# U's head blocks through a padded DRAM row instead of TensorE, keys and queries staged by ScalarE, new values opened by a transpose

### What is the reference?

```python
def step(carry, xs):
    W_t, W_avg = carry
    ...
    Ui = inv @ (Vi - Bi @ W_t)
    W_new = W_t + KiT @ Ui
    ...
    W_avg_new = coef1 * W_avg + coef2 * W_t + KiT @ (Ui * w_i)
    ...
    O_i = Qi @ W_avg * a + Qi @ W_t * c + T_mat * (Qi @ KiT) @ Ui
    return ((W_new, W_avg_new), O_i)
...
o = o * jax.lax.rsqrt(jnp.mean(o * o, axis=-1, keepdims=True) + 1e-06) * rms_w
return o.reshape(B, L, D) @ Wout.T + bout
```

### What was edited?

U no longer passes through TensorE and DVE. The sync engine writes each row of U into a DRAM row that is four times as long, its four blocks of 32 values 128 apart with zeros between, and reads the row back four times, each read shifted by 96 columns, so that block a of the row lands in columns 32a of its own 32 partitions of UX and the rest is zero. UF and UX have two buffers. ScalarE stages keys and queries: eight operations a quarter (four copies of 32 partitions of K into a KX that is zeroed once, four scaled copies of Q). The output matmuls read UX and write PSUM with heads of 8 columns at a stride. The new values begin with a transpose of X instead of a product with minus the identity; the sign is put into the output weights. The output's squares are kept in ST. The order of all work is another, and loads and stores have places in it. Declarations that only follow from this are left out below.

```diff
@@ -52,6 +52,14 @@
+PAD = 4 * P
+def landed(n, j, each=16):
+    return n.at(NJ // 2 * each, (j // 2 + 1) * each + 16)
@@ the order (places of each kind of work, in steps of 167 before and 177 after; cut)
...
-        u0=(179, 203, 248, 287),
-        u1=(187, 221, 260, 302),
-        S=(186, 216, 250, 303),
-        usum=(191, 202, 251, 297),
-        rep=(195, 229, 266, 309),
-        stage=(137, 196, 207, 285),
-        O=(200, 244, 281, 313),
+        blocks=(180, 206, 277, 338),
+        stage=(234, 246, 279, 362),
+        u0=(225, 244, 282, 319),
+        u1=(231, 259, 292, 336),
+        S=(226, 266, 341, 354),
+        usum=(232, 236, 290, 335),
+        rep=(242, 276, 322, 347),
+        spread=(245, 294, 339, 359),
+        O=(256, 298, 345, 364),
+        load=(15,),
+        store=(642,),
...
@@ -245,14 +256,14 @@
-        UF = sb("UF", P)
+        UF = sb("UF", 2, P)
-        UX = sb("UX", GB, P)
+        UX = sb("UX", 2, GB, P)
-        osq = UX.rearrange("p b d -> p (b d)")
+        osq = ST.rearrange("p b g t -> p (b g t)")
@@ -284,6 +295,10 @@
...
+        u_rows = nc.dram_tensor("u_rows", (2, P, PAD), F32).ap()
...
@@ -358,27 +373,63 @@
             sp.dma_start(w_all[:, :], weights).then_inc(weight_in, 16)
             sp.dma_start(whole[:, SPLIT["wproj"]:], split[:, SPLIT["wproj"]:]).then_inc(split_in, 16)
+            sp.wait_ge(cleared, 1)
+            for k in range(2):
+                sp.dma_start(u_rows[k], KTb[:, k].rearrange("p b t -> p (b t)")).then_inc(zeroed, 16)
+
             def load(n, u):
+                if isinstance(n.t, int) and n.t + n.c == 0:
+                    return
                 sp.wait_ge(xn_ready, done(n.at(1, -2)))
+                plain(sp)
                 sp.wait_ge(xb_ready, done(n.at(1, -2)))
+                plain(sp)
                 sp.dma_start(xin[:, u], x[n.at(1)]).then_inc(x_in[u], 16)
             def store(n, u):
                 sp.wait_ge(y_ready, done(n.at(NJ, NJ - 1)))
+                plain(sp)
                 sp.dma_start(out[n.at(1)], x1[:, u]).then_inc(y_out[u], 16)
-
-            load(Step(0, 1), 1)
-            load(Step(0, 2), 0)
-            with sp.Fori(2, STEPS - 3, 2) as t:
-                for u in range(2):
-                    load(Step(t, u + 1), 1 - u)
-                    store(Step(t, u).back(2), u)
-            load(Step(0, STEPS - 1), 1)
-            for n in range(STEPS - 4, STEPS):
-                store(Step(0, n), n % 2)
+            def keep_u(n, j):
+
+                if j == 0 and isinstance(n.t, int) and n.t + n.c == 0:
+                    sp.wait_ge(zeroed, 32)
+                sp.wait_ge(u_summed, done(n.at(2 * NJ, 2 * j)))
+                plain(sp)
+                sp.wait_ge(ux_in[j % 2], landed(n, j - 2, 64))
+                plain(sp)
+                sp.dma_start(u_rows[j % 2].rearrange("p (a c) -> p a c", a=4)[:, :, 0:CT],
+                             UF[:, j % 2, :].rearrange("p (a c) -> p a c", a=4)).then_inc(u_out[j % 2], 16)
+
+            def spread_u(n, j):
+
+                sp.wait_ge(u_out[j % 2], landed(n, j))
+                plain(sp)
+                sp.wait_ge(o_ps, done(n.at(NJ, j - 2)))
+                plain(sp)
+                rows = u_rows[j % 2].rearrange("(b s) c -> s b c", b=GB)
+                for a in range(4):
+                    sp.dma_start(UX[CT * a:CT * (a + 1), j % 2],
+                                 rows[:, :, (P - CT) * a:(P - CT) * a + P]).then_inc(ux_in[j % 2], 16)
+
+            def body(n, s, items):
+                for lag, item in items:
+                    kind, j = item[0], item[1]
+                    m, sm = n.back(lag), (s - lag) % SEGS
+                    u = sm % 2
+                    if kind == "load":
+                        load(m, u)
+                    elif kind == "store":
+                        store(m, u)
+                    elif kind == "rep":
+                        keep_u(m, j)
+                    elif kind == "spread":
+                        spread_u(m, j)
+
+            steps(sp, body)
             for s in y_out:
                 sp.wait_ge(s, 16 * (STEPS // 2 + 1))
@@ -444,7 +495,7 @@
                     pe.wait_ge(o_sb, done(n.at(NJ, j - 1)))
                 else:
                     pe.wait_ge(x1_ready, done(n.at(1, -1)))
-                pe.wait_ge(q_staged, done(n.at(NJ, j)))
+                pe.wait_ge(blocks_sb, done(n.at(NJ, j)))
                 for b in range(GB):
                     mm = pe.matmul(ps_b[:, b * P:(b + 1) * P], KX[:, j % 2, b].rearrange("p h t -> p (h t)"),
                                    QX[:, j % 2, b].rearrange("p g t -> p (g t)"), start=True, stop=True)
@@ -458,8 +509,7 @@
                     pe.wait_ge(kt_sb, done(n.at(NJ, j)))
                 pe.wait_ge(w_sb, done(n.at(2 * NJ, c - 1)))
                 fresh = s == 0 and c == 0
-                mm = pe.matmul(ps_a[:, 0:P], X[:, v, 0, j, :], minus_ident, start=True, stop=fresh,
-                               skip_group_check=True)
+                mm = pe.transpose(ps_a[:, 0:P], X[:, v, 0, j, :], ident)
                 if not fresh:
                     for b in range(GB):
                         r = slice(CT * b, CT * (b + 1))
@@ -484,15 +534,10 @@
                     pe.wait_ge(w_sb, done(n.at(2 * NJ, -1)))
                 add_states(ps_w, j, Uh[:, h, :], s == 0 and j == 0 and h == 0).then_inc(w_ps, 1)
-            def replicate(n, j):
-                pe.wait_ge(u_summed, done(n.at(2 * NJ, 2 * j)))
+            def outputs(n, s, v, j):
+                pe.wait_ge(q_staged, done(n.at(NJ, j)))
                 pe.wait_ge(s_sb, done(n.at(NJ, j)))
-                for b in range(GB):
-                    mm = pe.matmul(ps_b[:, b * P:(b + 1) * P], repsel[:, b, :], UF[:, :], start=True, stop=True)
-                mm.then_inc(rep_ps, 1)
-
-            def outputs(n, s, v, j):
-                pe.wait_ge(ux_sb, done(n.at(NJ, j)))
+                pe.wait_ge(ux_in[j % 2], landed(n, j, 64))
                 pe.wait_ge(z_sb, done(n.at(NJ, j - 1)))
                 fresh = s == 0 and j == 0
                 rows = [slice(CT * b, CT * (b + 1)) for b in range(GB)]
@@ -504,8 +549,9 @@
                         pe.matmul(ps_b[r, 0:P], QZ[:, j % 2, b, :], Zm[:, j % 2, b, :], start=False, stop=False,
                                   skip_group_check=True)
                 for g in range(4):
+                    heads = lambda ap: ap.rearrange("p (a g c) -> p g a c", a=4, g=4)[:, g]
                     for b, r in enumerate(rows):
-                        mm = pe.matmul(ps_b[r, 32 * g:32 * g + 32], ST[:, b, g, :], UX[:, b, 32 * g:32 * g + 32],
+                        mm = pe.matmul(heads(ps_b[r, 0:P]), ST[:, b, g, :], heads(UX[:, j % 2, b, :]),
                                        start=fresh and g == 0, stop=g == 3, skip_group_check=True)
                 mm.then_inc(o_ps, 1)
@@ -665,6 +710,17 @@
                     ins = act.activation(sq[:, :, TOK * b:TOK * (b + 1)], norm.rearrange("p (x t) -> p x t", x=2), ACT.Copy,
                                          scale=batchmask[:, b:b + 1])
                 ins.then_inc(inverse_spread, 1)
+
+            def blocks(n, u, j):
+
+                act.wait_ge(units, done(n.at(2, 1)))
+                act.wait_ge(s_ps, done(n.at(NJ, j - 2)))
+                Kj, Qj = (t[:, u, j, :].rearrange("p (b t) -> p b t", b=GB) for t in (K, Q))
+                for h in range(4):
+                    r = slice(32 * h, 32 * h + 32)
+                    act.copy(KX[r, j % 2, :, h, :], Kj[r])
+                    ins = act.activation(QX[:, j % 2, :, h, :], Qj, ACT.Copy, scale=headmask[:, CT * h:CT * h + 1])
+                ins.then_inc(blocks_sb, 1)
             def keys(n, j):
                 act.wait_ge(k_ps, done(n.at(NJ, j)))
@@ -785,7 +844,7 @@
                 if part == 0:
                     dve.wait_ge(const_in, 16)
                     dve.wait_ge(weight_in, 32)
-                    dve.tensor_scalar(wout_s[:, :], wout, rmsw, None, ALU.mult).then_inc(ready, 1)
+                    dve.tensor_scalar(wout_s[:, :], wout, rmsw, -1.0, ALU.mult, ALU.mult).then_inc(ready, 1)
                 cols = SPLIT_COLS[part]
                 dve.wait_ge(w_high_in, part + 1)
                 dve.tensor_tensor(w_low[:, cols], whole[:, cols], w_high[:, cols], ALU.subtract).then_inc(weights_split, 1)
@@ -868,6 +927,7 @@
                 dst = (K, Q)[x_]
                 dve.wait_ge(q_staged, done(n.at(NJ, -NJ - 1)))
+                dve.wait_ge(blocks_sb, done(n.at(NJ, -NJ - 1)))
                 dve.wait_ge(o_ps, done(n.at(NJ, -NJ - 1)))
                 dve.tensor_tensor(by_chunk(dst[:, u]), ps_prep[:, :].rearrange("p (b j t) -> p j b t", b=GB, j=NJ),
                                   cv[:, x_].rearrange("p b (j t) -> p j b t", j=NJ), ALU.mult).then_inc(units, 1)
@@ -908,15 +968,10 @@
             def state(n, j, h):
                 c = 2 * j + h
-                dve.wait_ge(o_ps, done(n.at(NJ, j - 1)))
+                if h == 1:
```

(101 more changed lines are left out.)

### Where does the old version spend its time?

One profiled execution on the slowest core, in us unless ns is written; L12 is line 12 of the kernel. 1 busy time (PEld: TensorE's weight loads), 2 busy tenths in 40 slices (PEclk: granted clock), 3 DMA queues, 4 the chain that ended last, 5 costly groups with the idle time before them and its releaser, 6 DMA issues.

```text
span 1470.2 us, 44281 instructions
## 1 busy us (share of the span) xinstructions
PE 1311.3 (89%) x16560; PEld 993.9 (68%) x16560; DVE 1149.2 (78%) x2202; ACT 768.1 (52%) x1829; POOL 860.9 (59%) x1332
## 2 busy tenths in 40 slices
PE   2537699999999999999999999999999999999987
PEld 1123568677776868677686867777686777768776
DVE  4475879798897979798797979888797988977542
ACT  3223355656465555656465565645555565645354
POOL 0417366574756757474676657475674747567233
PEclk9998699999999999999999999999999999999999
DMA  3000000000000000000000000000000000000000
GB/s 155 0 8 2 1 2 2 16 2 17 2 17 2 17 2 2 16 3 19 2 16 2 2 16 2 17 2 19 2 16 2 2 17 2 10 2 9 2 8 8
DMA packets 5409, 16.28 MB, mean 11 GB/s; under 512 B 576, under 2 KB 576, under 8 KB 4800
## 3 DMA queue, kind: packets, MB, share of 16 engines
q1 hardware_dynamic: 5184, 13.28, 2.5%
HBM read 9.09 MB, written 4.19 MB: 9 GB/s over the span
## 4 chain that ended last, share of the span: by engine, by line
PE 39%; DVE 31%; issue 19%; ACT 6%; POOL 3%; DVEq 1%; ACTq 0%; POOLq 0%
DVE X L890 9%; DVE tmp L888 8%; PE ps_prep L432 6%; PE ps_f L393 6%; PE ps_f L395 4%; PE ps_f L394 4%; DVE cv L853 3%; PE ps_b L491 2%; PE ps_f L563 2%; PE ps_prep L427 2%; PE ps_f L564 2%; DVE xn L820 2%; DVE x2n L820 2%; DVE hid L997 2%; PE ps_w L476 1%
## 5 line engine op out<-in xcount | busy, mean ns | idle before, releaser
L997 DVE TENSOR_TENSOR hid<-silu,ps_f 128x512 f32<-128x512 f32 x240 | 164.2, 685 | 123.8 <-PE ps_f L395 96.8
L1105 POOL TENSOR_TENSOR UF<-Uh 128x128 f32<-128x128 f32 x64 | 36.8, 575 | 379.0 <-ACT Uh L682 379.0
L393 PE MATMUL ps_f<-x2T_high,w_low 128*128 128x512 f32 (+1 forms) x496 | 239.4, 483 | 16.6 <-DVE hid L997 13.4
L735 ACT ACTIVATE silu<-ps_f 128x512 f32<-128x512 f32 x240 | 141.3, 594 | 201.0 <-PE ps_f L395 141.8
L729 ACT ACTIVATE wsum<-ps_f,mixw 128x128 f32<-128x128 f32 x576 | 163.1, 369 | 126.7 <-PE ps_f L564 126.6
L890 DVE TENSOR_TENSOR X<-X,tmp 128x960 f32<-128x960 f32 (+14 forms) x240 | 203.1, 846 | 9.3 <-issue 4.7
L888 DVE TENSOR_TENSOR tmp<-G,X 128x960 f32<-128x960 f32 (+14 forms) x240 | 191.3, 797 | 21.3 <-POOL G L1086 13.2
L563 PE MATMUL ps_f<-w_all,hid 128*128 128x128 f32 x1024 | 200.3, 277 | 1.5 <-DVE hid L997 0.9
L564 PE MATMUL ps_f<-w_all,hid 128*128 128x128 f32 x1024 | 198.8, 276 | 0.0
L394 PE MATMUL ps_f<-x2T_low,w_high 128*128 128x512 f32 (+1 forms) x496 | 197.1, 397 | 0.0
L395 PE MATMUL ps_f<-x2T_high,w_high 128*128 128x512 f32 (+1 forms) x496 | 196.7, 397 | 0.0
(11 more groups left out here) (130 smaller groups left out, 2572.3 us busy)
## 6 DMA issues: line engine op xcount, KB each, us to landing
xin<-in_x SPq DMA_DIRECT2D x16, 256.0 KB, 2.7
out_y<-x SPq DMA_DIRECT2D x16, 256.0 KB, 2.1
hid<-in_split SPq DMA_DIRECT2D x1, 1925.0 KB, 12.6
w_all<-in_weights SPq DMA_DIRECT2D x1, 1352.5 KB, 8.4
c_all<-in_consts SPq DMA_DIRECT2D x1, 1243.0 KB, 5.4
hid<-in_split SPq DMA_DIRECT2D x1, 256.0 KB, 5.6
```

The costliest lines, as they stand in the source:

```text
L393: pe.matmul(o, lhs[1], rhs[0], start=True, stop=False)
L997: dve.tensor_tensor(hid[:, k, :], silu[:, k % 2, :], bank[:, :], ALU.mult).then_inc(ffn_dve, 1)
```

### What were the times without the change?

| what | value |
|---|---|
| median time of 3 runs | 1473.19 us (1472.39 to 1473.56) |
| span of the profiled execution | 1470.2 us |
| TensorE matmul busy | 1311.3 us (89%) |
| DVE busy | 1149.2 us (78%) |
| ScalarE busy | 768.1 us (52%) |
| GpSimd busy | 860.9 us (59%) |
| first and last of the 16 output stores start | 258.1 us, 1467.7 us |
| DMA, mean | 11 GB/s |

### What happened to the run time?

Change in run time: -0.85%.

The median of five runs fell from 1473.56 us to 1460.91 us, a ratio of 0.9915 (95% interval 0.9894 to 0.9936): 12.7 us, or 0.85%, where 66 us were forecast. The span of the profiled execution is 1459.1 us.

A forecast was written before the change was run, and what follows sets the result against it. TensorE was taken to bound the kernel where the change acts. Saving 5.6 us a step there, less 1.5 us for ScalarE, gave about 4.1 us, 66 us over 16 steps: 1406 us predicted, range 1378 to 1442.

The forecast's parts named there:

- the sum: Per steady step, 5.6 us of TensorE work saved less 1.5 us for ScalarE, about 4.1 us; 66 us over 16 steps.
- 90 us of TensorE, and nearly all of it lies where TensorE is the limit: Removing replication matmuls (72.0 us) and opening new values with transposes (about 18 us) saves TensorE 5.6 us a step.
- DVE does not take over: In the steady step, DVE loses the 43.7 us masking multiply, falls to about 65.5 us and does not become the limit.
- The charge for ScalarE: Eight added staging operations a quarter, 160 us in all, delay ScalarE's in-order queue that empties TensorE's banks: 1.5 us a step.
- The trip through DRAM: Writing and rereading U takes 3 to 4 us each way, 6 to 8 in all, hidden by over 10 us before O.
- The slow case: Round trip takes 12 us rather than 7, TensorE waits about 1.5 us at each O; 1500 us; slower 0.09.
- The step of 80.6 us: Spacing of stores in the steady stretch, taken as a step holding about 77 us of TensorE work and 68 of DVE.

### Why was the prediction wrong?

The direction held and the size did not: 12.7 us came where 66 were forecast. A steady step, which was to lose 4.1 us, lost 0.9 (83.4 to 82.5 us).

**The main cause.** The new order puts one ScalarE instruction, the square root of the second layer norm, ahead of the copy of the first half's new values; in the kernel before it stands behind it. ScalarE works in order, so the copy waits for DVE's moments, and the next state matmul waits 1.74 us for the copy in each step. The granted clock then falls to 1.2 GHz for a few microseconds. With that instruction moved behind the copy alone, the kernel took 1431.57 us instead of 1460.91: 29 us of the missing 53 came back, 2.3 us a step. The opposite move made the kernel before 24 us slower (1500.0 us against 1475.7). This is the step of the prediction that failed first: the sum had no term for the new order. It took the new places only to see how far the outputs lie behind the new values, and did not ask of the other pairs what each engine has in its queue ahead of a result that TensorE needs.

**"90 us of TensorE, and nearly all of it lies where TensorE is the limit."** This step failed too. The work was sized right: the replication's 72.0 us are gone, and the opening of the new values fell by 15 us where 18 were forecast. But with four matmuls a quarter put back in the replication's stead (without DVE's mask, and with the root still ahead), those matmuls were busy 73.5 us and the kernel took 1491.32 us, only 30 us more. So in the new kernel their removal is worth less than half of the time that they are busy. TensorE idled 22 us less in that run, mostly in two waits: the one for GpSimd's G was 18.6 us without the added matmuls and 7.8 with them, the one for DVE's Wm 12.2 and 4.0. So, by the profiles, part of the freed time had become waiting for these two results. Over the whole profile of the changed kernel TensorE's busy time fell by 56.6 us (1311.3 to 1254.7), not by the 87 that were removed. The matmuls that stayed took some 30 us longer, with a mean granted clock of 0.959 against 0.981, and TensorE's idle time grew by 45.5 us (158.9 to 204.4).

A further new wait is the third quarter's output for DVE's scaled scores, some 1.65 us a step (23.4 us in all, 1.0 before). It is not freed time: with the matmuls put back it was still 19.4 us. Moving the score matmul 28 places earlier left the time at 1462.21 us, and the wait moved to another DVE result. TensorE near 96% busy and DVE at 84% was read as "DVE does not take over"; as an average it does not, but in the 8 us ahead of this output DVE is busy 7.93 us. The 25 us by which the kernel with the root moved still misses the forecast are not split further by any run. What the transposes are worth on their own was not tried.

**The charge for ScalarE, 1.5 us a step.** Its size in work was right (177.5 us against 160 estimated). What that work costs in time is not shown. With the staging back on GpSimd the kernel took 1537.72 us, 77 us more, with new waits of TensorE for GpSimd's products ahead of the score and output matmuls (10.5 and 18.4 us between 400 and 1200 us), and the prediction gave the relief of GpSimd no value at all. The charge feared that ScalarE's queue would hold up a result that TensorE needs. That happened, but through the root: with the staging left on ScalarE and the root moved, the 1.74 us wait went.

**The trip through DRAM.** Right: the transfers landed 2.1 and 2.0 us after issue, where 3 to 4 each were allowed. In the steady step the last read of a quarter is issued about 4 us after the write, so the whole trip takes a little over 6 us by an estimate from these rows, where 6 to 8 were allowed. No wait of TensorE for UX shows. The slow case, 12 us for the trip, did not arise.

**The start.** Not in the sum: ScalarE's wait for the zeroed DRAM rows stands ahead of its first cast of weights, and the cast starts at 17.38 us instead of 11.99. The first sum of new values follows at 99.8 us instead of 95.0. What this is worth at the end is not shown: the wait was put off only together with two other edits, and that kernel took 1435.75 us, no better than with the root moved alone.

**The step of 80.6 us.** It was the mean spacing of the stores, and the last ones come closer while the pipeline empties. The same wait ahead of a new-value matmul at 501.26 and 584.66 us in the trace of before gives 83.4 us. The sum did not hang on it.

### What carries over to other kernels?

When a change comes with a new fixed order, price the order as well as the work: for each result that the limiting engine needs, look at what stands ahead of it in its producer's queue and what that in turn waits for. Moving one 0.30 us instruction was worth 29 us here, more than twice the whole change. Work taken from an engine that is 96% busy need not return its busy time, since the results that it needs from other engines come no sooner (30 of 73.5 us here); put the work back alone to see what it is worth.

### What did the runs show of the hardware?

A DVE copy of 128x4 values took from 169 to 1262 ns, median 170 in the 32 of the kernel after. The one that holds up the square root starts at 501.74 us, 0.04 us behind a GpSimd addition of 1.26 us, and ends 0.03 us behind it. The Trainium skill, page "SBUF — State Buffer", section "Who interferes with whom", says that GpSimd and DVE share a pair of ports as an exclusive lock, that a copy can enter a mode that takes the pair, and that whoever issues first has it for the whole instruction while the other blocks. The trace agrees, 1.25 us instead of 0.17. In the kernel before with the root moved ahead, no GpSimd operation ran beside the copy; it took 0.17 us, and the gap was 1.50 us all the same, so the order makes such a wait without the slow copy. In the kernel after, though, the slow copy is part of the wait: the root started 0.03 us behind the copy, so with a copy of 0.17 us the gap of 1.74 would have been about 0.7 us, by an estimate from these rows. No run tried this. With the root moved the copy is still slow (1.26 us from 494.83 us), and DVE's xT_low, for which TensorE then waits 0.88 us, starts only as it ends, at 496.00 us.

The clock fell after some gaps and not after others of nearly the same length. In the kernel after, the gap of 1.74 us, in a stretch where TensorE was busy 1.26 of 3 us, was followed by 0.57. In the kernel before with the root ahead, the gap of 1.50 us, with 1.50 of 3 us busy, was not; these rows show it:

```profile
515.00:518.00 3.00, 1.50 (x42) 1.27 (x42) 1.64 (x10) 1.56 (x7) 0.25 (x1) 1.00 0.00 0
518.00:522.00 4.00, 3.24 (x87) 2.59 (x86) 3.43 (x8) 2.33 (x8) 3.41 (x6) 1.00 0.02 6
```

So a short wait can cost more than its length. Moving the root shortened the profiled execution by 28.0 us. The gap on TensorE went from 1.74 us to 0.88 us a step (at another matmul), and idle time fell by 11.4 us in all. The other 16.6 us is TensorE's busy time, from 1254.7 to 1238.1 us for the same 15920 matmul instructions, which fits the clock that no longer falls; the clock alone was not varied.
